# Small attention: one key tile's exponentials on VectorE, weighed last

## The chip, the cores and the metric

The kernel runs on one core of one Trainium2 chip. A time is the device time of one execution in microseconds (us). Three runs of the kernel before took 2029.22, 2029.5 and 2031.55 us, a median of 2029.5. One more execution was profiled: it took 2031.1 us, and the span of its trace is 2029.4 us. Engines: TensorE (PE, with its weight loads as PEld), VectorE (DVE), ScalarE (ACT), GpSimd (POOL), SyncE (SP).

## The reference

A network of six residual stages runs over 2048 tokens of 128 features in float32, each on the layer norm of the stage before: a top-1 mixture of experts, a small attention, the same mixture again, a top-2 mixture, a wide attention, the top-2 mixture again. Only the small attention is touched by the change. It has 16 heads of 8 features; its values are its keys:

```
k = (x @ Wk).reshape(b, t, h, s).transpose(0, 2, 1, 3)
q = (x @ Wq).reshape(b, t, h, s).transpose(0, 2, 1, 3)
v = (x @ Wk).reshape(b, t, h, s).transpose(0, 2, 1, 3)
dot = jnp.einsum('bhqd,bhkd->bhqk', q * scale, k * scale)
attn = jax.nn.softmax(dot, axis=-1)
out = jnp.einsum('bhqk,bhkd->bhqd', attn, v)
out = out.transpose(0, 2, 1, 3).reshape(b, t, e)
return out @ Wo + bo
```

With 2048 queries and keys that is 16 x 2048 x 2048 exponentials.

## The kernel before, in words

The function `attention_small` (from line 717) works in blocks. A block is one of 4 groups of 4 heads with one of 4 chunks of 512 queries, 16 blocks in all (`NI`), group by group. Within a block there are 16 key tiles of 128 keys (`NT`). For each key tile the scores of the 4 heads, transposed (keys on partitions, queries along the free axis), are made by 4 matmuls into two pairs of PSUM banks; a pair (two heads, 128x1024) is one step n of the 32 in a block (`JT`), 512 in the stage (`TOTAL`). Three pairs of banks turn in a ring (`RING`), so scores of pair n need the pair n - 3 to have been read.

ScalarE does nothing but exponentials (L948): one instruction a pair, from PSUM into one of six buffers in SBUF (`probs`). No maximum is subtracted, since a bound on the scores worked out ahead of the loop (`safe`) allows it; where it doesn't, a second, guarded copy of the VectorE and TensorE programs runs, with row maxima (L953, L1080). In the trace the unguarded one runs.

TensorE works in the order of its program. For key tile kt of block `it` it waits until both exponentials of the tile are done, gives the scores of two further pairs (L1036, three and four pairs ahead of the tile's first), and then weighs the tile (L1049): four matmuls with the values, one for each head into its 32 partitions, accumulate in one bank (`ACC`) over the 16 tiles. The values have a column of ones, so the sum of the weights comes with them. Into this run four jobs are put: `sums` of the block before at key tile 1 (spreads the sums of weights over each head's partitions), `project` of the block before at key tile 5 (times Wo), and at key tiles 8 and 12 one `row_tile` each, the projection of 512 columns of keys or queries of the next group (only in the first three groups). These share one bank (`EPI`).

VectorE, also in program order, in block `it`: `divide` of the block before (L977: reciprocal of the sums, product with the weighted values), `add_to_x` of the block before (L983), `split` of the two row tiles (L992: two instructions each, into the rounded and the remaining part), and at the end `take_weighted` (L973), the copy of the block's accumulated bank into SBUF, behind which the bank is free again. There is no planner: the order is that of the loops. No DMA runs inside the stage.

Of the kernel before, what the change touches and what calls it, by code (L numbers as in the profile page):

```python
# [19 lines left out]
ALU = mybir.AluOpType  # L20
# [696 lines left out]
def attention_small(k):  # L717
# [11 lines left out]
    TURNS = 2  # L729
    ACC, EPI = 6, 7  # L730
    TILES = 2 * NCH

    with ExitStack() as ctx:
# [179 lines left out]
        minus_max = sb("minus_max", [P, TPC])  # L913
        shift = sb("shift", [P, G, TPC, P])

        score_done, exp_done, pv_done = sem("score_done"), sem("exp_done"), sem("pv_done")
# [8 lines left out]
        def next_tiles(it):  # L925
# [3 lines left out]
            return (first, first + 1) if g + 1 < NG else ()  # L929

        def rows_for(it):

            g, qc = it // NCH, it % NCH
            return g * TILES + NCH + qc + 1
# [6 lines left out]
        @block.scalar  # L941
        def _(act):
            for n in range(TOTAL):
                act.wait_ge(score_done, n + 1)
                if n >= PROBS:
                    act.wait_ge(pv_done, (n - PROBS) // 2 + 1)
                bank = 2 * (n % RING)
                nc.scalar.activation(probs[:, n % PROBS, :, :], ps[:, bank:bank + 2, :], ACT.Exp, scale=SCALE)\  # L948
                    .then_inc(exp_done, 1)

        def dve_program(dve, guarded):
# [40 lines left out]
            def split(n):  # L992
# [7 lines left out]
                    .then_inc(rows_ready, 1)  # L1000

            for it in range(NI):
                if guarded:
                    row_maxima(it)
                elif it > 0:
                    divide(it - 1)
                    add_to_x(it - 1)
                if not guarded:
                    for n in next_tiles(it):
                        split(n)  # L1010
                take_weighted(it)
                if guarded:
# [16 lines left out]
        def pe_program(pe, guarded):  # L1029
# [19 lines left out]
            def weigh(it, kt):  # L1049
                if kt == 0 and it > 0:  # L1050
                    pe.wait_ge(acc_copied, it)
                for h in range(G):
                    n = it * JT + 2 * kt + h // 2
                    last = nc.tensor.matmul(ps[W * h:W * (h + 1), ACC, :], v_strip[:, kt, it // NCH * G + h, :],  # L1054
                                            probs[:, n % PROBS, h % 2, :], start=(kt == 0), stop=(kt == NT - 1))
                last.then_inc(pv_done, 1)

            def sums(it):


                pe.wait_ge(acc_copied, it + 1)
                nc.tensor.matmul(ps[:, EPI, :], sum_row[:], weighted[:], start=True, stop=True).then_inc(sums_done, 1)  # L1062

# [8 lines left out]
            def row_tile(n, it):  # L1072
                g, side, cols, _ = tile_of(n)
                if it >= 1:
                    pe.wait_ge(x_added, it)
                pe.wait_ge(rows_ready, n)
# [3 lines left out]
            def row_maxima(it):  # L1080
                for n in range(G * NT):
# [3 lines left out]
                    elif it > 0:  # L1085
                        pe.wait_ge(exp_done, it * JT)
                    score(ps[:, n % 2, :], it, h, kt, True).then_inc(max_score, 1)
# [13 lines left out]
            for it in range(NI):  # L1101
# [5 lines left out]
                for kt in range(NT):  # L1107
                    m = it * NT + kt

                    pe.wait_ge(exp_done, 2 * m + 2)  # L1110
                    for n in (2 * m + 3, 2 * m + 4):
                        if n < (TOTAL if not guarded else (it + 1) * JT):
                            scores(n)
                    weigh(it, kt)
                    if not guarded and it > 0 and kt == 1:
                        sums(it - 1)
                    if not guarded and it > 0 and kt == 5:
                        project(it - 1)
                    if not guarded and kt in (8, 12):
                        for n in next_tiles(it)[kt // 12:kt // 12 + 1]:  # L1120
                            row_tile(n, it)
                if guarded:
# [528 lines left out]
```

## Time and profile before

| | us |
|---|---|
| median of three runs | 2029.5 |
| the profiled execution | 2031.1 |
| its span | 2029.4 |
| TensorE busy in the span | 1844.6 |
| ScalarE busy | 1185.5 |
| VectorE busy | 1179.7 |
| GpSimd busy | 44.7 |
| the 512 exponentials of the small attention (L948), busy | 475.3 |

Busy time is a sum over the whole span, in which the stages have different limits; a stretch of its own has to be looked at for the stage in question. In the rows below a line of a timeline has the start, the duration, engine, line, operation, output and inputs, and a count where several instructions in a row are merged; in square brackets the idle time of that engine before it and what ended it. Where matmuls are merged the duration runs to the end of the last one, whose end is modelled, so the next ones may start before it. The granted clock (PEclk) is 1.00 at TensorE's 2.4 GHz and 0.50 at 1.2 GHz.

### The profile page before, as it was taken

To read this page: it belongs to the slowest core of one execution; us is meant where nothing else is said; L and a number is where in the kernel's file an instruction comes from. 1 tells how busy PE (TensorE), PEld (TensorE's weight loads), DVE (VectorE), ACT (ScalarE), POOL (GpSimd) and SP (SyncE) were. 2 spreads that over 40 slices of the span, in tenths; PEclk is the share of its full clock that TensorE was granted. 3 is DMA by queue.
4 is the path that set the end of the run, shared out by engine and by line. 5 is a ranking of instruction groups with operands and counts; after the bars stand their busy time and mean duration, and the time that the engine had idled before them with its cause. 6 is when DMAs were issued, how large, how long until landed. Compare 5 with 4: busy or idle time off the path is not lost. (4 is left out here: it accounts for less than half of the span.)

```text
span 2029.4 us, 34154 instructions
## 1 busy us (share of the span) xinstructions
PE 1844.6 (91%) x14452; PEld 780.7 (38%) x14452; DVE 1179.7 (58%) x1672; ACT 1185.5 (58%) x1379; POOL 44.7 (2%) x43
## 2 busy tenths in 40 slices
PE   2987999989888398979999999999999999999968
PEld 1862222222222186643333333333333333333336
DVE  5572222222212557747677777767676777768766
ACT  1318999999999321355555555555555555555532
POOL 2002000000000200010000000000000000000000
PEclk7999999999999699989999999999999999999979
DMA  5000000000000000100000000000000000000000
GB/s 139 1 1 2 1 1 1 1 1 1 1 1 1 1 1 16 28 1 1 1 2 1 1 1 1 2 1 2 1 1 2 1 2 1 1 1 1 1 2 21
DMA packets 21070, 12.58 MB, mean 6 GB/s; under 512 B 10928, under 2 KB 18736, under 8 KB 20912
## 3 DMA queue, kind: packets, MB, share of 16 engines
q1 hardware_dynamic: 20912, 10.32, 2.1%
q8 instruction: 118, 1.93, 0.4%
q14 instruction: 40, 0.33, 0.1%
HBM read 9.27 MB, written 1.05 MB: 5 GB/s over the span
## 5 line engine op out<-in xcount | busy, mean ns | idle before, releaser
L1350 ACT ACTIVATE s_a_probs<-banks 128x1024 f32<-128x1024 f32 x512 | 524.3, 1024 | 426.3 <-PE banks L1448 426.3
L1448 PE MATMUL banks<-s_a_q_rows,s_a_k_rows 64*64 64x512 f32 x4096 | 534.7, 592 | 2.1 <-PEq L1172 1.8
L1475 PE MATMUL banks<-s_a_probs,s_a_values 64*64 64x512 f32 x4096 | 532.8, 591 | 0.7 <-DVE s_a_weighted L1391 0.7
L1418 DVE TENSOR_TENSOR s_a_part_sum<-s_a_probs,s_a_part_sum 128x1024 f32<-128x1024 f32 x384 | 453.2, 1222 | 78.6 <-ACT s_a_probs L1350 78.6
L948 ACT ACTIVATE s_a_probs<-banks 128x1024 f32<-128x1024 f32 x512 | 475.3, 1072 | 19.6 <-PE banks L1033 19.6
L1054 PE MATMUL banks<-s_a_probs,s_a_v_strip 128*32 128x512 f32 x2048 | 274.0, 607 | 0.3 <-ACT s_a_probs L948 0.3
L1475 PEld LDWEIGHTS banks<-s_a_probs,s_a_values 64*64 64x64 f32 x4096 | 153.6, 133 | 288.5 <-issue 265.3
L1448 PEld LDWEIGHTS banks<-s_a_q_rows,s_a_k_rows 64*64 64x64 f32 x4096 | 150.3, 133 | 260.4 <-issue 248.6
L1033 PE MATMUL banks<-s_a_q_rows,s_a_k_rows 32*128 32x512 f32 x1024 | 131.0, 498 | 59.5 <-ACT s_a_probs L948 48.4
L1395 DVE RECIPROCAL s_a_inverse<-banks 128x512 f32<-128x512 f32 x32 | 107.4, 3358 | 90.3 <-PE banks L1488 90.3
L1033 PEld LDWEIGHTS banks<-s_a_q_rows,s_a_k_rows 32*128 32x128 f32 x1024 | 49.4, 182 | 274.4 <-ACT s_a_probs L948 267.4
L1418 DVE TENSOR_TENSOR s_a_part_sum<-s_a_probs 128x1024 f32<-128x1024 f32 x64 | 78.4, 1226 | 95.5 <-ACT s_a_probs L1350 95.5
L979 DVE RECIPROCAL s_a_inverse<-banks 128x512 f32<-128x512 f32 x16 | 53.7, 3358 | 61.2 <-PE banks L1062 61.2
L975 DVE COPY s_a_weighted<-banks 128x512 f32<-128x512 f32 x16 | 11.1, 692 | 108.2 <-PE banks L1054 108.2
L1054 PEld LDWEIGHTS banks<-s_a_probs,s_a_v_strip 128*32 128x32 f32 x2048 | 40.4, 108 | 64.9 <-issue 59.3
L691 PE MATMUL banks<-xn_transposed,t_w_all 128*128 128x512 f32 x128 | 63.0, 594 | 0.6 <-PEq L182 0.6
L995 DVE TENSOR_SCALAR s_a_k_rows<-banks,s_a_sign 128x512 fp32r<-128x512 f32 x12 | 9.0, 751 | 85.9 <-PE banks L1077 85.9
L1519 PE MATMUL banks<-xn_transposed,a_w_all 64*64 64x512 f32 x224 | 57.8, 589 | 0.0
L1525 PE MATMUL banks<-xn_transposed,a_w_all 64*64 64x512 f32 x224 | 57.8, 589 | 0.0
L995 DVE TENSOR_SCALAR s_a_q_rows<-banks,s_a_sign 128x512 fp32r<-128x512 f32 x12 | 9.0, 751 | 68.9 <-PE banks L1077 68.9
L673 DVE SCALAR_TENSOR_TENSOR x_tokens<-banks,s_t_weight_d,x_tokens 128x128 f32<-128x128 f32 x128 | 36.0, 345 | 14.9 <-PE banks L700 13.6
L989 DVE TENSOR_TENSOR x_tokens<-x_tokens,banks 128x512 f32<-128x512 f32 x16 | 11.0, 689 | 57.9 <-PE banks L1068 57.9
(356 smaller groups left out, 1616.4 us busy)
## 6 DMA issues: line engine op xcount, KB each, us to landing
t_w_all<-in_L_ffn_w_dram SPq DMA_DIRECT2D x1, 2048.0 KB, 9.0
x_tokens<-in_L_attn_x_dram SPq DMA_DIRECT2D x4, 256.0 KB, 4.0
t_w_all<-in_L_ffn_w_dram SPq DMA_DIRECT2D x2, 512.0 KB, 5.9
out_dram<-x_tokens SPq DMA_DIRECT2D x4, 256.0 KB, 2.3
t_b_all<-in_L_ffn_b_dram SPq DMA_DIRECT2D x1, 512.0 KB, 8.1
a_w_all<-in_L_attn_Wq_dram SPq DMA_DIRECT2D x1, 512.0 KB, 4.4
a_w_all<-in_L_attn_Wk_dram SPq DMA_DIRECT2D x1, 512.0 KB, 6.7
a_w_all<-in_L_attn_Wv_dram SPq DMA_DIRECT2D x1, 512.0 KB, 8.3
```

Of the source, the lines that this page charges most:

```text
L691: nc.tensor.matmul(ps[:, n % 4, :], w1[:, e, :], k.xnT[:, c * CH:(c + 1) * CH], start=True, stop=True).then_inc(up_done, 1)
L948: nc.scalar.activation(probs[:, n % PROBS, :, :], ps[:, bank:bank + 2, :], ACT.Exp, scale=SCALE)\
L979: nc.vector.reciprocal(inverse[:], ps[:, EPI, :]).then_inc(inverse_ready, 1)
L1033: return nc.tensor.matmul(out, k_rows[rows, g % 2, kt * P:(kt + 1) * P], q_rows[rows, g % 2, q0:q0 + CH], start=True, stop=last)
L1054: last = nc.tensor.matmul(ps[W * h:W * (h + 1), ACC, :], v_strip[:, kt, it // NCH * G + h, :], probs[:, n % PROBS, h % 2, :], start=(kt == ...
L1350: nc.scalar.activation(probs[:, n % PROBS, :, :], ps[:, bank:bank + 2, :], ACT.Exp, scale=SCALE)\
L1395: nc.vector.reciprocal(inverse[:], ps[:, EPI, :]).then_inc(inverse_ready, 1)
L1418: nc.vector.tensor_tensor(part_sum[:, j % 2, :, :], probs[:, (it * NT + j) % PROBS, :, :], other, ALU.add)\
L1448: ins = nc.tensor.matmul(ps[half(c), bank, :], k_rows[half(s), par, kt * P + D * c:kt * P + D * (c + 1)], q_rows[half(s), it % 2, :], star ...
L1475: last = nc.tensor.matmul(ps[half(s), ACC + r, :], values[half(r), pair % 2, j, half(s)], probs[half(r), n % PROBS, s, :], start=(j == 0), ...
L1519: ins = nc.tensor.matmul(ps[half(c), PROJ, :], w_all[half(r), 0, 2 * q_pair + c, :], k.xnT[half(r), q_cols], start=(turn == 0), stop=(turn ...
L1525: ins = nc.tensor.matmul(ps[half(c), EPI, :], w_all[half(r), 1, 2 * k_pair + c, :], k.xnT[half(r), k_cols], start=(turn == 0), stop=(turn ...
```

## The change

Of each block's 32 pairs, the two of key tile 0 (`OWN`) no longer go to ScalarE. VectorE reads each from PSUM (`take_scores`, one instruction that scales to the base 2 and bounds from below), which frees the banks, and then works out 2 to that power (`exponential`): rounding by adding a large constant, the fraction by subtraction, the whole part shifted into the exponent bits, a polynomial of degree 5 in the fraction by Horner's rule, and the product: nine instructions on 128x1024 each, all but one waiting for the one ahead. The results lie in buffers of their own (`own_probs`).

TensorE starts a block's accumulation with key tile 1 and weighs tile 0 after tile 15, once both results are there. At key tile 0 it waits for the two reads instead of two exponentials. The jobs between move: the row tiles to key tiles 0 and 2, `sums` to 5, `project` to 11; `sums` also waits for the add to x before it and for the split of the row tiles. VectorE's order in a block becomes: the two reads, the splits, the first polynomial, `divide`, the second polynomial, `add_to_x`, `take_weighted`.

```diff
@@ -728,6 +728,14 @@
     RING, PROBS = 3, 6
     TURNS = 2
     ACC, EPI = 6, 7
+
+    OWN = 2
+    LOG2E = 1.4426950408889634
+
+    ROUND = 1.5 * 2.0 ** 23 + 127.0
+
+    POWER = (1.0, -0.6931469670622914, 0.24022119724099184, -0.055507132775314875, 0.009675541324038583,
+             -0.0013276470688485878)
     TILES = 2 * NCH
 
     with ExitStack() as ctx:
@@ -912,6 +920,12 @@
         running_max = sb("running_max", [P, CH])
         minus_max = sb("minus_max", [P, TPC])
         shift = sb("shift", [P, G, TPC, P])
+        own_probs = sb("own_probs", [P, OWN, 2, CH])
+        power_of = sb("own_exponent", [P, OWN, 2, CH])
+        rounded = sb("own_rounded", [P, 2, CH])
+        fraction = sb("own_fraction", [P, 2, CH])
+        whole = sb("own_whole", [P, 2, CH], I32)
+        own_taken, own_step, own_ready = sem("own_scores_taken"), sem("own_step"), sem("own_probs_ready")
 
         score_done, exp_done, pv_done = sem("score_done"), sem("exp_done"), sem("pv_done")
         acc_copied, sums_done, inverse_ready, attended_ready, out_done, x_added = (
@@ -928,6 +942,14 @@
             first = (g + 1) * TILES + 2 * qc
             return (first, first + 1) if g + 1 < NG else ()
 
+        def weighed_by(it, kt):
+
+            return it * NT + (kt if kt else NT)
+
+        def exps_by(it, kt):
+
+            return it * (JT - OWN) + 2 * kt
+
         def rows_for(it):
 
             g, qc = it // NCH, it % NCH
@@ -941,9 +963,14 @@
         @block.scalar
         def _(act):
             for n in range(TOTAL):
+                if n % JT < OWN:
+                    continue
                 act.wait_ge(score_done, n + 1)
-                if n >= PROBS:
-                    act.wait_ge(pv_done, (n - PROBS) // 2 + 1)
+                before = n - PROBS
+                if before >= 0 and before % JT < OWN:
+                    before -= PROBS
+                if before >= 0:
+                    act.wait_ge(pv_done, weighed_by(before // JT, before % JT // 2))
                 bank = 2 * (n % RING)
                 nc.scalar.activation(probs[:, n % PROBS, :, :], ps[:, bank:bank + 2, :], ACT.Exp, scale=SCALE)\
                     .then_inc(exp_done, 1)
@@ -999,15 +1026,49 @@
                                                in1=rows.bitcast(F32), op0=ALU.mult, op1=ALU.add)\
                     .then_inc(rows_ready, 1)
 
+            def step(ins):
+                steps[0] += 1
+                ins.then_inc(own_step, 1)
+                dve.wait_ge(own_step, steps[0])
+
+            def take_scores(it):
+                for n in range(OWN):
+                    bank = 2 * ((it * JT + n) % RING)
+                    dve.wait_ge(score_done, it * JT + n + 1)
+                    nc.vector.tensor_scalar(power_of[:, n, :, :], ps[:, bank:bank + 2, :], SCALE * LOG2E, -126.0,
+                                            ALU.mult, ALU.max).then_inc(own_taken, 1)
+
+            def exponential(it, n):
+
+                dve.wait_ge(own_taken, it * OWN + n + 1)
+                step(nc.vector.tensor_scalar(rounded[:], power_of[:, n, :, :], ROUND, None, ALU.add))
+                step(nc.vector.scalar_tensor_tensor(out=fraction[:], in0=rounded[:], scalar=ROUND,
+                                                    in1=power_of[:, n, :, :], op0=ALU.subtract, op1=ALU.subtract))
+                nc.vector.tensor_scalar(whole[:], rounded[:].bitcast(I32), 23, None, ALU.logical_shift_left)
+                poly = own_probs[:, n, :, :]
+                step(nc.vector.tensor_scalar(poly, fraction[:], POWER[5], POWER[4], ALU.mult, ALU.add))
+                for more in (0.0, POWER[3], POWER[2], POWER[1]):
+                    step(nc.vector.scalar_tensor_tensor(out=poly, in0=poly, scalar=more, in1=fraction[:],
+                                                        op0=ALU.add, op1=ALU.mult))
+                nc.vector.scalar_tensor_tensor(out=poly, in0=poly, scalar=POWER[0],
+                                               in1=whole[:].bitcast(F32), op0=ALU.add, op1=ALU.mult)\
+                    .then_inc(own_ready, 1)
+                dve.wait_ge(own_ready, it * OWN + n + 1)
+
+            steps = [0]
             for it in range(NI):
                 if guarded:
                     row_maxima(it)
-                elif it > 0:
-                    divide(it - 1)
-                    add_to_x(it - 1)
+                take_scores(it)
                 if not guarded:
                     for n in next_tiles(it):
                         split(n)
+                exponential(it, 0)
+                if not guarded and it > 0:
+                    divide(it - 1)
+                exponential(it, 1)
+                if not guarded and it > 0:
+                    add_to_x(it - 1)
                 take_weighted(it)
                 if guarded:
                     divide(it)
@@ -1047,18 +1108,26 @@
                 ins.then_inc(score_done, 1)
 
             def weigh(it, kt):
-                if kt == 0 and it > 0:
+                if kt == 1 and it > 0:
                     pe.wait_ge(acc_copied, it)
+                if kt == 0:
+                    pe.wait_ge(own_ready, (it + 1) * OWN)
                 for h in range(G):
                     n = it * JT + 2 * kt + h // 2
+                    weights = probs[:, n % PROBS, h % 2, :] if kt else own_probs[:, h // 2, h % 2, :]
                     last = nc.tensor.matmul(ps[W * h:W * (h + 1), ACC, :], v_strip[:, kt, it // NCH * G + h, :],
-                                            probs[:, n % PROBS, h % 2, :], start=(kt == 0), stop=(kt == NT - 1))
+                                            weights, start=(kt == 1), stop=(kt == 0))
                 last.then_inc(pv_done, 1)
 
             def sums(it):
 
-
                 pe.wait_ge(acc_copied, it + 1)
+                if it > 0:
+                    pe.wait_ge(x_added, it)
+                if not guarded:
+                    made = next_tiles(it + 1)
+                    if made:
+                        pe.wait_ge(rows_ready, made[-1] + 1)
                 nc.tensor.matmul(ps[:, EPI, :], sum_row[:], weighted[:], start=True, stop=True).then_inc(sums_done, 1)
 
             def project(it):
@@ -1071,8 +1140,9 @@
 
             def row_tile(n, it):
                 g, side, cols, _ = tile_of(n)
-                if it >= 1:
-                    pe.wait_ge(x_added, it)
+                done = it if guarded else it - 1
+                if done >= 1:
+                    pe.wait_ge(x_added, done)
                 pe.wait_ge(rows_ready, n)
                 nc.tensor.matmul(ps[:, EPI, :], w_copies[:, side, g, :], k.xnT[:, cols], start=True, stop=True)\
                     .then_inc(projected, 1)
...
@@ -1107,18 +1177,23 @@
                 for kt in range(NT):
                     m = it * NT + kt
 
-                    pe.wait_ge(exp_done, 2 * m + 2)
+                    if kt == 0:
+                        pe.wait_ge(own_taken, (it + 1) * OWN)
+                    else:
+                        pe.wait_ge(exp_done, exps_by(it, kt))
                     for n in (2 * m + 3, 2 * m + 4):
                         if n < (TOTAL if not guarded else (it + 1) * JT):
                             scores(n)
-                    weigh(it, kt)
-                    if not guarded and it > 0 and kt == 1:
+                    if kt > 0:
+                        weigh(it, kt)
+                    if not guarded and kt in (0, 2):
+                        for n in next_tiles(it)[kt // 2:kt // 2 + 1]:
+                            row_tile(n, it)
+                    if not guarded and it > 0 and kt == 5:
                         sums(it - 1)
-                    if not guarded and it > 0 and kt == 5:
+                    if not guarded and it > 0 and kt == 11:
                         project(it - 1)
-                    if not guarded and kt in (8, 12):
-                        for n in next_tiles(it)[kt // 12:kt // 12 + 1]:
-                            row_tile(n, it)
+                weigh(it, 0)
                 if guarded:
                     sums(it)
                     project(it)
```

## Rows read from the trace of the kernel before

**Rows 1.** Stretches: length; busy PE, PEld, DVE, ACT, POOL (instructions); clock; DMA share; GB/s.

```profile
170.38:667.40 497.02, 441.37 (x3271) 115.90 (x3271) 118.20 (x109) 475.50 (x513) 4.55 (x1) 0.99 0.00 1
```

**Rows 2.** The same view: one block of group 1, one of the last group.

```profile
359.53:390.65 31.12, 28.05 (x206) 7.43 (x206) 8.43 (x8) 29.76 (x33) 0.00 (x0) 1.00 0.00 1
576.41:606.63 30.22, 26.08 (x202) 6.84 (x202) 5.43 (x4) 29.54 (x34) 0.00 (x0) 1.00 0.01 1
```

**Rows 3.** Timeline of all engines across one block and its end.

```profile
340.81 0.51 PE L1033 MATMUL banks<-s_a_q_rows,s_a_k_rows 32*128 32x512 f32 x4
...
341.35 5.61 ACT L948 ACTIVATE s_a_probs<-banks 128x1024 f32<-128x1024 f32 x6 [0.36 <-PE banks L1033]
...
345.69 1.12 PE L1077 MATMUL banks<-xn_transposed,s_a_w_copies 128*128 128x512 f32 x2
...
346.75 0.50 PE L1033 MATMUL banks<-s_a_q_rows,s_a_k_rows 32*128 32x512 f32 x4
346.85 0.75 DVE L995 TENSOR_SCALAR s_a_k_rows<-banks,s_a_sign 128x512 fp32r<-128x512 f32 x1 [5.25 <-PE banks L1077]
...
355.05 9.27 ACT L948 ACTIVATE s_a_probs<-banks 128x1024 f32<-128x1024 f32 x10 [0.33 <-PE banks L1033]
...
358.40 1.06 PE L1054 MATMUL banks<-s_a_probs,s_a_v_strip 128*32 128x512 f32 x8
359.53 0.69 DVE L975 COPY s_a_weighted<-banks 128x512 f32<-128x512 f32 x1 [3.37 <-PE banks L1054]
```

**Rows 4.** Timeline of VectorE: the first block's copy, and a block of the last group.

```profile
203.96 0.69 DVE L975 COPY s_a_weighted<-banks 128x512 f32<-128x512 f32 x1 [3.37 <-PE banks L1054]
...
576.41 0.69 DVE L975 COPY s_a_weighted<-banks 128x512 f32<-128x512 f32 x1 [17.05 <-PE banks L1054]
581.10 3.36 DVE L979 RECIPROCAL s_a_inverse<-banks 128x512 f32<-128x512 f32 x1 [4.00 <-PE banks L1062]
584.49 0.69 DVE L981 TENSOR_TENSOR s_a_attended<-s_a_weighted,s_a_inverse 128x512 f32<-128x512 f32 x1
```

**Rows 5.** Groups of VectorE's instructions in the span (line, names, shapes, count, busy us, mean ns).

```profile
L1418 DVE TENSOR_TENSOR s_a_part_sum<-s_a_probs,s_a_part_sum 128x1024 f32<-128x1024 f32 x384 | 453.2, 1222 | 78.6 <-ACT s_a_probs L1350 78.6
...
L464 DVE TENSOR_SCALAR s_t_onehot_a<-s_t_slot_row_a,slot_of_row 128x512 fp32r<-128x512 f32 x64 | 27.1, 484 | 3.8 <-PE banks L505 2.5 <-PE banks L567 1.2
...
L240 DVE SCALAR_TENSOR_TENSOR s_ln_shift_a<-s_ln_mean_var_a,s_ln_rstd_a 128x16 f32<-128x16 f32 x3 | 0.5, 176 | 0.1
```

**Rows 6.** Busy time in stretches around falls and a rise of TensorE's clock; columns as in rows 1.

```profile
141.70:142.40 0.70, 0.64 (x4) 0.42 (x4) 0.00 (x0) 0.00 (x1) 0.00 (x0) 1.00 0.00 0
142.40:143.10 0.70, 0.01 (x1) 0.00 (x0) 0.65 (x3) 0.00 (x0) 0.00 (x0) 1.00 0.00 0
143.10:145.00 1.90, 0.00 (x0) 0.00 (x0) 1.35 (x6) 0.00 (x0) 0.00 (x0) 0.51 0.00 0
...
170.40:177.20 6.80, 5.20 (x26) 1.45 (x30) 0.00 (x0) 5.52 (x7) 0.69 (x1) 0.50 0.01 2
177.30:184.00 6.70, 5.86 (x52) 1.39 (x48) 0.00 (x0) 6.70 (x9) 3.77 (x1) 1.00 0.00 0
...
668.60:672.10 3.50, 0.00 (x0) 0.00 (x0) 3.46 (x2) 0.00 (x0) 0.00 (x0) 1.00 0.00 0
672.20:672.70 0.50, 0.00 (x1) 0.00 (x1) 0.45 (x1) 0.00 (x0) 0.00 (x0) 0.50 0.00 0
```

**Rows 7.** Timeline of all engines at the start of the stage.

```profile
170.38 1.21 PE L1033 MATMUL banks<-s_a_q_rows,s_a_k_rows 32*128 32x512 f32 x6 [5.03 <-issue]
171.20 4.76 ACT L948 ACTIVATE s_a_probs<-banks 128x1024 f32<-128x1024 f32 x5 [0.63 <-PE banks L1033]
...
173.19 0.80 PE L1033 MATMUL banks<-s_a_q_rows,s_a_k_rows 32*128 32x512 f32 x4 [1.60 <-ACT s_a_probs L948]
...
173.92 1.94 PE L1054 MATMUL banks<-s_a_probs,s_a_v_strip 128*32 128x512 f32 x8
...
175.78 0.80 PE L1033 MATMUL banks<-s_a_q_rows,s_a_k_rows 32*128 32x512 f32 x4
```

More of the change, by code:

```diff
@@ L1085, in row_maxima @@
                     elif it > 0:
-                        pe.wait_ge(exp_done, it * JT)
+                        pe.wait_ge(exp_done, it * (JT - OWN))
                     score(ps[:, n % 2, :], it, h, kt, True).then_inc(max_score, 1)
```

## The prediction

> **What bounds the kernel now.** I first cut the span into stages. The small attention takes 497.0 of the 2029.4 us, and ScalarE is busy for 475.5 of them [rows 1]; nothing in the change touches another stage. Then I looked at one block of 512 queries (16 key tiles, 32 exponentials of 128x1024). From the copy of its weighted sums at 359.53 to the next one's at 390.65 a block is 31.1 us; of these ScalarE is busy 29.76, TensorE 28.05, VectorE 8.43 [rows 2, 3]. In the last head group, without the projections of the next group's rows, copies stand 30.22 us apart (576.41 to 606.63) [rows 2, 4]. Third, the timeline: ten exponentials in a run last 9.27 us and six 5.61, so one costs 0.915 us, and 32 cost 29.28 [rows 3]. The rest of the block is breaks. When TensorE does an extra job (sum row, output projection, a row tile: 1.06 us each) behind its scores and weighing, ScalarE runs dry, idles 0.33 us, and loses the 0.13 us that the last instruction of a run outlasts its slot (5.61 - 5 x 0.915 = 1.04): 0.46 a break. Four breaks give 31.1, the last group's two give 30.2: both as measured. So ScalarE sets the pace, TensorE is a tenth behind, VectorE has some 23 us free.
>
> **What is removed.** Two of 32 exponentials a block: 1.83 us. One of the four breaks goes as well: the first row tile now stands at key tile 0, which no longer weighs anything, and 0.44 us of scores with 1.06 us of row tile fit under the 1.62 us that TensorE waits there for exponentials anyway. Best case 2.3 us a block.
>
> **What VectorE gets.** Per block two reads of a score pair from PSUM, and twice a chain of nine instructions on 128x1024: six with two tensors, three with one. Nothing of this shape with an immediate scalar is in this stage. Two-tensor arithmetic on 128x1024 takes 1222 ns in the wide attention; scalar_tensor_tensor with an immediate has a fixed part of about 0.16 us (176 ns for 16 columns) [rows 5], so 1.23 us each. A read from PSUM: the copy of 512 columns takes 0.69 [rows 3], i.e. about 0.16 and one column a cycle of 1.04 ns; 1.23 us for 1024. One-tensor arithmetic within SBUF does 512 columns in 484 ns [rows 5], two columns per 1.04 ns and 0.22 us; with 0.16 us fixed that is 0.69 us for 1024, and 1.23 if an instruction doesn't get the double rate (the integer shift is the doubtful one: no row shows a large one). I take 0.69, the nearer row. Each step waits for the one before; such a link costs 0.03 us (581.10 + 3.36 to 584.49 [rows 4]). One chain: 6 x 1.23 + 3 x 0.69 + 9 x 0.03 = 9.7 us (10.2 with a slow shift, 11.3 with three slow ones).
>
> **The new cycle at the end of a block.** This decides. The tile that VectorE computes is weighed last, then VectorE copies the sums, and only behind that copy, in its own order, takes the next block's two pairs; and TensorE's scores for pair 3 need the banks of pairs 0 and 1. Let E be the end of a block's last exponential. TensorE: scores (0.44), weighing of tile 15 (1.0), weighing of tile 0 from E+1.48; the copy starts 1.13 later (358.40 to 359.53 [rows 3]), E+2.61; 0.69 for it, 0.04, and 2 x 1.23 for the two reads: E+5.8. ScalarE has just one pair (number 2) to work on meanwhile. Before, pairs followed without a gap. So pair 3 starts at E+5.8+0.06+0.54 (a signal, estimated from the 0.03 to 0.1 between other engines; scores to exponential, 340.81 to 341.35 [rows 3]) = E+6.4 instead of about E+0.8: 5.6 us lost, against 2.3 saved. Even with free polynomials a block is 30 x 0.915 + 5.6 + 1.4 = 34.4 us, in the last group 34.0.
>
> **VectorE's own chain.** Let D be the end of the two reads. With row tiles, VectorE splits both before it begins the first polynomial. The second is issued after key tile 2's weighing, at about D+4.95; its first split follows 1.16 later (345.69 to 346.85), two splits take 1.54: D+7.65. Then 9.7, reciprocal and product 4.1 (the sums at key tile 5 are there by D+12), 9.7: D+31.15. The project at key tile 11, near D+22, needs the product at D+21.5: met, barely. From there 0.06 to the weighing of tile 0, 1.13, 0.69, 2.45, 0.1 in links: 35.6 us, and the add to x falls beside the weighing. That exceeds ScalarE's 34.4, so VectorE is the bound there by 1.2 us; in the last group there are no splits and its chain (about 31 us) is covered.
>
> **The clock.** At every boundary TensorE idles 3.3 us, from the end of tile 0's weighing to the next scores, and where VectorE is late also 1.2 us just before it. The granted clock fell from 1.00 to 0.50 (2.4 to 1.2 GHz) after 3.7 us of idleness at 672.2, but also at 143.1, after 0.7 us [rows 6]; idleness of 3.3 us beside thin work is thus likely to bring it down. The Trainium skill (TensorE: Matmul & The Clock Gate, What's actually happening) ties the low level to the engine having been idle; taken strictly, a fully idle stretch, the broken gaps here would keep 2.4 GHz and the sum would be the first rival's. The fall at 143.1, soon after matmuls, does not bear the strict reading out. At the stage's start it came back nearly 7 us after the first scores, which were followed by a pause of 1.6 us [rows 6, 7]. That start is at 1.2 GHz and prices it: scores 0.73 instead of 0.44, a weighing 1.86 instead of 1.0, scores to exponential 0.82 instead of 0.54 [rows 7]. I let the low clock last about 5 us past D, less than there, since TensorE is busy at once. Then: scores to D+0.79, row tile (1.06 scaled like the weighing: 1.97, an estimate) to 2.76, next scores to 3.49, weighing to 5.35, then full clock: scores, weighing to 6.79, second row tile, splits from 7.95 to D+9.5. That is 1.85 us more for VectorE's chain (37.4 us) and as much for ScalarE's (36.2). In the last group, without row tiles, pair 7 starts at D+5.11 instead of 4.26: 34.8 us.
>
> **The sum.** Blocks 1 to 11: 37.4 - 31.1 = 6.3, times 11: 69. Last four: 34.8 - 30.2 = 4.6, times 4: 18.4. Block 0: it began at 1.2 GHz before, too (scores at 170.38, copy at 203.96 [rows 4, 7]); reads end at 173.7, pair 3 starts 0.9 later, 28 x 0.915 + 1.04 to its last exponential's end, one break and 1.2 us of low clock, copy 2.6 after that: 205.5, or 1.5 more. The end of the stage is as before. In all 89 us. On the profiled execution's 2031.1 us that is 2120; on the median of 2029.5 it is 2118.5. I say 2120.
>
> **Rivals.**
> 1. The clock stays at 2.4 GHz across the boundaries. Blocks 1 to 11 then take 35.6 (11 x 4.5 = 50), the last four 34.0 (15), block 0 is the same: +66, 2096 us. For it: 3.3 us is less than the 3.7 us before the fall at 672.2. Against: the fall at 143.1.
> 2. VectorE's one-tensor instructions run at the single rate. Shift alone: 2 x 0.54 x 11 = 12 more, 2132 us; all three: 36 more, 2156. The last group hides both. For it: no row of a large shift, or of this immediate form. Against: 484 ns for 512 columns.
> 3. Faster: the boundary costs nothing, because VectorE takes the two pairs while TensorE still has scores to give, and the freed 2.3 us a block come through: 16 x 2.3 = 37 us, 1993. It decides from the point where the reads end no later than E+0.8. For it: scores of pairs 0 to 2 are done early, and VectorE is 73% free today. Against: the read stands behind the copy in VectorE's program, and the copy behind the weighing of tile 0, which stands behind E.
> 4. VectorE's chain shorter than priced, so that ScalarE's cycle with the clock's loss (36.2) holds: 13 us less, 2107. Inside the range.
>
> That the polynomial path isn't run at all could only come from the guarded branch; its row maxima don't occur in the trace, and the test for it is untouched.
>
> **Chances.** Forecast (2110 to 2126, boundary, VectorE and clock together, with rival 4 beside it) 0.58; rival 1 0.18; rival 2 0.20, mostly the shift; rival 3 0.03; anything else 0.01. The range of 2088 to 2148 takes in rival 1 and the slow shift and leaves out three slow instructions and the gain. Faster by over 0.2% (about what a measurement of this kernel can tell) 0.03, within 0.2% 0.01, slower 0.96.
>
> **What would show it.** In the changed kernel's trace: exponentials on ScalarE 480 and not 512, at the same 0.915; once a block an idle time of ScalarE of 4 to 5 us before pair 3, released by TensorE, which waited for VectorE's read; copies of the sums 37.4 us apart, 34.8 at the end; VectorE some 30 us busy a block; granted clock of the stage well under 0.99, with low stretches right behind each boundary; TensorE's weighing of tile 0 released by VectorE in blocks 1 to 11, by nobody in the last group. An idle time under 1 us before pair 3 would make the forecast wrong in its main step, a clock of 1.00 in its third; copies over 38.5 us apart would say that VectorE's instructions are dearer.

## The result and the profile after

The changed kernel takes 2110.5 us (median of four runs, 2109.0 to 2111.0) where the kernel before, run beside it, takes 2029.4: a ratio of 1.0396, with a 95% interval of 1.0378 to 1.0414. The change costs 81 us. The forecast was 2120.

The profiled execution took 2111.0 us with a span of 2109.3, 79.9 more than before. All of it lies in the small attention: the last copy of weighted sums starts at 746.71 instead of 666.65, 80.1 later. (The stage's first scores came 1.0 earlier in this execution, at 169.34 instead of 170.38, so the stage itself is 81.1 longer.) The page's costliest groups, and those of VectorE's new instructions in the stage (line, names, shapes, count, busy us, mean ns, idle time before them):

```profile
L975 ACT ACTIVATE s_a_probs<-banks 128x1024 f32<-128x1024 f32 x480 | 451.0, 1056 | 124.2 <-PE banks L1094 124.0
...
L1051 DVE SCALAR_TENSOR_TENSOR s_a_own_probs<-s_a_own_probs,s_a_own_fraction 128x1024 f32<-128x1024 f32 x128 | 156.8, 1225 | 4.4
...
L1038 DVE TENSOR_SCALAR s_a_own_exponent<-banks 128x1024 f32<-128x1024 f32 x32 | 37.5, 1214 | 2.2 <-PE banks L1094 2.2
...
L1047 DVE TENSOR_SCALAR s_a_own_whole<-s_a_own_rounded 128x1024 int32<-128x1024 int32 x32 | 22.2, 694 | 1.1
...
L1044 DVE TENSOR_SCALAR s_a_own_rounded<-s_a_own_exponent 128x1024 f32<-128x1024 f32 x32 | 21.9, 685 | 0.0
...
L1118 PE MATMUL banks<-s_a_own_probs,s_a_v_strip 128*32 128x512 f32 x128 | 16.9, 601 | 6.7 <-DVE s_a_own_probs L1053 6.7
```

ScalarE has 32 exponentials fewer and 24.3 us less to do (475.3 before), but it now idles 124 us ahead of them, nearly always for scores (L1094). The copies show how this spreads: the first one, the twelfth and the sixteenth, in VectorE's timeline (start, duration, engine, line, operation; idle time before it in brackets).

```profile
205.04 0.69 DVE L1002 COPY s_a_weighted<-banks 128x512 f32<-128x512 f32 x1 [3.54 <-PE banks L1118]
...
609.66 0.69 DVE L1002 COPY s_a_weighted<-banks 128x512 f32<-128x512 f32 x1 [0.47 <-PE banks L1118]
...
746.71 0.69 DVE L1002 COPY s_a_weighted<-banks 128x512 f32<-128x512 f32 x1 [4.28 <-PE banks L1118]
```

Blocks 1 to 11 take (609.66 - 205.04) / 11 = 36.78 us each, and the last four 34.26; the trace of before has 31.11 and 30.12 for the same means, in line with [rows 2, 4]. The first copy is 1.1 later, at the end of a first block that took 2.1 longer from its first scores on. So 1.1 + 62.4 (11 x 5.67) + 16.6 (4 x 4.145) = 80.1 us, all found. The bracket of the twelfth copy says more than its length: VectorE waits 0.47 us for the weighing of tile 0 there and 4.28 in the last block. In blocks 1 to 11 VectorE comes to the copy only just in time, in the last group it has time to spare.

The stage as a whole, one block with row tiles and one of the last group (length; busy PE, PEld, DVE, ACT, POOL with instructions; clock; DMA share; GB/s), the answer to [rows 1, 2]:

```profile
169.30:748.30 579.00, 475.02 (x3272) 123.28 (x3272) 450.41 (x429) 451.21 (x481) 4.54 (x1) 0.92 0.00 1
351.60:388.30 36.70, 30.35 (x206) 7.90 (x206) 29.19 (x29) 28.24 (x30) 0.00 (x0) 0.91 0.00 1
678.78:712.96 34.18, 27.33 (x202) 7.09 (x202) 26.18 (x24) 28.13 (x30) 0.00 (x0) 0.95 0.00 1
```

No engine is busy for more than 83% of such a block, and the clock's mean fell from 0.99 to 0.92. Where the time goes is seen at the end of a block, in the timeline of all engines:

```profile
312.98 1.02 ACT L975 ACTIVATE s_a_probs<-banks 128x1024 f32<-128x1024 f32 x1 [0.64 <-PE banks L1094]
...
313.22 1.23 DVE L1053 SCALAR_TENSOR_TENSOR s_a_own_probs<-s_a_own_probs,s_a_own_whole 128x1024 f32<-128x1024 f32 x1
...
314.50 1.06 PE L1118 MATMUL banks<-s_a_own_probs,s_a_v_strip 128*32 128x512 f32 x8 [0.60 <-DVE s_a_own_probs L1053]
315.63 0.69 DVE L1002 COPY s_a_weighted<-banks 128x512 f32<-128x512 f32 x1 [0.47 <-PE banks L1118]
316.24 2.35 DVE L1038 TENSOR_SCALAR s_a_own_exponent<-banks 128x1024 f32<-128x1024 f32 x2
...
318.64 0.70 PE L1094 MATMUL banks<-s_a_q_rows,s_a_k_rows 32*128 32x512 f32 x4 [3.08 <-DVE s_a_own_exponent L1038]
...
319.37 1.94 ACT L975 ACTIVATE s_a_probs<-banks 128x1024 f32<-128x1024 f32 x2 [5.37 <-PE banks L1094]
```

It is read from the bottom up. Pair 3's exponential starts at 319.37, after 5.37 us of nothing, because its scores started at 318.64; these waited for VectorE's two reads, these stood behind the copy, the copy behind the weighing of tile 0, and that behind the last step of the second polynomial. The block's last exponential had ended at 312.34; between there and 319.37 ScalarE had one to work on, pair 2 (312.98).

### The profile page after: what moved, and what is told of

Same layout as the page of the kernel before. It is cut to its first block and busy times, and to the rows that moved or that the text cites. A ratio compares the mean times of both kernels' runs of the same rounds, so it can differ in the third digit from the quotient of the medians.

```text
span 2109.3 us, 34455 instructions
## 1 busy us (share of the span) xinstructions
PE 1876.0 (89%) x14452; PEld 786.9 (37%) x14452; DVE 1511.5 (72%) x1992; ACT 1161.3 (55%) x1347; POOL 44.7 (2%) x43
## 5 line engine op out<-in xcount | busy, mean ns | idle before, releaser
L1425 ACT ACTIVATE s_a_probs<-banks 128x1024 f32<-128x1024 f32 x512 | 524.4, 1024 | 426.1 <-PE banks L1523 426.1
L975 ACT ACTIVATE s_a_probs<-banks 128x1024 f32<-128x1024 f32 x480 | 451.0, 1056 | 124.2 <-PE banks L1094 124.0
L1118 PE MATMUL banks<-s_a_probs,s_a_v_strip 128*32 128x512 f32 x1920 | 270.9, 638 | 0.3 <-ACT s_a_probs L975 0.3
L1094 PE MATMUL banks<-s_a_q_rows,s_a_k_rows 32*128 32x512 f32 x1024 | 141.0, 538 | 101.1 <-DVE s_a_own_exponent L1038 48.2
L1094 PEld LDWEIGHTS banks<-s_a_q_rows,s_a_k_rows 32*128 32x128 f32 x1024 | 52.8, 196 | 333.1 <-ACT s_a_probs L975 263.5
L1051 DVE SCALAR_TENSOR_TENSOR s_a_own_probs<-s_a_own_probs,s_a_own_fraction 128x1024 f32<-128x1024 f32 x128 | 156.8, 1225 | 4.4
L1493 DVE TENSOR_TENSOR s_a_part_sum<-s_a_probs 128x1024 f32<-128x1024 f32 x64 | 78.4, 1225 | 95.3 <-ACT s_a_probs L1425 95.3
L1118 PEld LDWEIGHTS banks<-s_a_probs,s_a_v_strip 128*32 128x32 f32 x1920 | 38.8, 111 | 64.7 <-issue 63.4
L673 DVE SCALAR_TENSOR_TENSOR x_tokens<-banks,s_t_weight_c,x_tokens 128x128 f32<-128x128 f32 x128 | 36.0, 344 | 12.5 <-PE banks L700 11.5
L1571 PEld LDWEIGHTS banks<-a_wp_all,s_a_attended 128*128 128x128 f32 x256 | 31.8, 195 | 30.3 <-issue 25.2
L1429 ACT ACTIVATE s_a_q_rows<-banks 128x512 f32<-128x512 f32 x31 | 18.5, 597 | 44.3 <-PE banks L1594 44.3
```

The source lines that it names most:

```text
L673: last = nc.vector.scalar_tensor_tensor(out=k.x[:, t, :], in0=ps[:, 4 + n % 3, i * P:(i + 1) * P], scalar=weight[:, t, e:e + 1], in1=k.x[: ...
L1051: step(nc.vector.scalar_tensor_tensor(out=poly, in0=poly, scalar=more, in1=fraction[:], op0=ALU.add, op1=ALU.mult))
L1094: return nc.tensor.matmul(out, k_rows[rows, g % 2, kt * P:(kt + 1) * P], q_rows[rows, g % 2, q0:q0 + CH], start=True, stop=last)
L1493: nc.vector.tensor_tensor(part_sum[:, j % 2, :, :], probs[:, (it * NT + j) % PROBS, :, :], other, ALU.add)\
```

## The experiments

The theory had three parts: a hand-over at the end of each block, VectorE's arithmetic beside it, and the clock that falls in the gap. Its rivals were that the arithmetic alone is the price, or the order of the weighing. The first three experiments are a square: arithmetic taken away, reads moved ahead, and both.

**One step for the polynomial.** VectorE still reads the two pairs and writes the tile's weights, in one instruction each instead of nine; the exponential itself is left out.

```diff
 def exponential(it, n):
     dve.wait_ge(own_taken, it * OWN + n + 1)
-    step(nc.vector.tensor_scalar(rounded[:], power_of[:, n, :, :], ROUND, None, ALU.add))
...
+    nc.vector.tensor_scalar(own_probs[:, n, :, :], power_of[:, n, :, :], 1.0, None, ALU.mult)\
         .then_inc(own_ready, 1)
```

> The polynomial is left out: VectorE copies the scaled score into the buffer of the weights by one instruction on 128x1024 instead of nine, so the weights of tile 0 are wrong and everything else is as in the changed kernel. Theory (the boundary chain weighing, copy, two reads, scores costs most, VectorE's arithmetic only about 0.7 us in each of blocks 1 to 11, by which the weighing of tile 0 now starts after ScalarE's last exponential allows it): 8 us less than the changed kernel, about 2102 us, with copies still 36 us apart and ScalarE still idle for over 5 us before pair 3. Rival (VectorE's arithmetic is what costs): with 17 us of it a block gone the time falls to 2029 or below, towards 2000.

Measured: 2101.2 us, ratio to the kernel before 1.0355 (1.0337 to 1.0372). Blocks 1 to 11 take 35.71 us instead of 36.78, the last four 34.56 instead of 34.26. The clock fell at all 15 boundaries here too. Eight of nine instructions on two pairs a block are gone, and nine of 81 us with them. The timeline at the end of a block:

```profile
311.82 1.04 PE L1108 MATMUL banks<-s_a_own_probs,s_a_v_strip 128*32 128x512 f32 x8
...
312.93 0.69 DVE L1002 COPY s_a_weighted<-banks 128x512 f32<-128x512 f32 x1 [6.84 <-PE banks L1108]
313.54 2.35 DVE L1038 TENSOR_SCALAR s_a_own_exponent<-banks 128x1024 f32<-128x1024 f32 x2
...
315.94 0.80 PE L1084 MATMUL banks<-s_a_q_rows,s_a_k_rows 32*128 32x512 f32 x4 [3.08 <-DVE s_a_own_exponent L1038]
...
316.77 1.94 ACT L975 ACTIVATE s_a_probs<-banks 128x1024 f32<-128x1024 f32 x2 [4.67 <-PE banks L1084]
```

VectorE now idles 6.84 us before the copy, nobody waits for the tile's weights, and yet TensorE's 3.08 us are the same to the hundredth and ScalarE's idle time is 4.67. The hand-over alone, with the low clock that follows it, holds a block at 35.7.

**Reads ahead of the copy.** All the arithmetic stays; in VectorE's program the next block's two reads come before the copy of the sums.

```diff
-    take_scores(it)
+    if guarded or it == 0:
+        take_scores(it)
...
+    if not guarded and it + 1 < NI:
+        take_scores(it + 1)
     take_weighted(it)
```

> The changed kernel with nothing left out; only VectorE takes the next block's two pairs ahead of the copy of the weighted sums. Theory (both chains matter, the boundary in all blocks, VectorE's own in blocks 1 to 11): in the last group, where VectorE has room, the block falls by the 3.4 us that pair 3 no longer waits; in blocks 1 to 11 VectorE's polynomial ends too late, and only the 1.1 us go by which the reads no longer wait for the weighing: 4 x 3.4 + 11 x 1.1 = 25 us less than the changed kernel, about 2085 us, down to 2073 if TensorE's shorter pause leaves the clock up. Rival (with the reads first the whole loss is gone, as it was with the polynomial left out): about 2031.

Measured: 2074.5 us, ratio 1.0220 (1.0204 to 1.0235); 34.89 us in blocks 1 to 11, 30.79 in the last four. That is 10 us less than the 2085 expected: the last group gave back what was expected, blocks 1 to 11 gave 1.9 us each where 1.1 was. The 2073 named for a clock that stays up lies close, but the clock did not stay up. In the timeline the two reads now run while TensorE weighs:

```profile
305.09 1.06 PE L1121 MATMUL banks<-s_a_own_probs,s_a_v_strip 128*32 128x512 f32 x8 [0.62 <-DVE s_a_own_probs L1053]
305.68 2.35 DVE L1038 TENSOR_SCALAR s_a_own_exponent<-banks 128x1024 f32<-128x1024 f32 x2
...
308.08 0.51 PE L1097 MATMUL banks<-s_a_q_rows,s_a_k_rows 32*128 32x512 f32 x4 [1.92 <-DVE s_a_own_exponent L1038]
...
308.62 1.94 ACT L975 ACTIVATE s_a_probs<-banks 128x1024 f32<-128x1024 f32 x2 [4.03 <-PE banks L1097]
```

The last group, where VectorE has time, is back to within 0.7 us of before. In blocks 1 to 11 the reads come only when the second polynomial is through, and ScalarE still idles 4.03 us: there VectorE's chain decides. There the clock still fell to 0.50, at 11 of the 15 boundaries (here from 308.7 to 312.1), but for 6.8 us at only three of them and for 3.4 at the others. At the remaining four boundaries TensorE doesn't pause, and it stayed up.

**Both.** The one step of the first experiment and the order of the second.

> As the kernel with one instruction in place of nine (weights of tile 0 wrong), and VectorE takes the next block's two pairs ahead of the copy of the weighted sums, not behind it. Theory: the second read ends 1.85 us after the last exponential, the scores of pair 3 wait only for the weighing of tile 0 (2.5 us after it), and of the 5.6 us lost at a boundary 2.3 stay; TensorE no longer idles for 3 us there, so the clock stays at 2.4 GHz. A block is 27.45 + 2.3 + 1.4 = 31.1 us, in the last group 30.6: about 2032 us (2025 to 2040), the changed kernel's whole loss gone. Rival (the order of copy and reads doesn't matter): same as the kernel with one instruction alone, about 2102.

Measured: 2030.9 us, ratio 1.0004 (0.9995 to 1.0014), the same as before. Blocks take 30.90 and 30.36 us. Seen alone, the arithmetic is worth 9 us (2110.5 to 2101.2) and the order 36 (to 2074.5); together they are worth 80. That is the mark of two chains side by side: taking one away uncovers the other. With the reads behind the copy the arithmetic costs 36.78 - 35.71 = 1.07 us a block, with the reads ahead 34.89 - 30.90 = 3.99. The second figure holds a share of the clock, which still fell with the reads alone moved and stayed at 1.00 at all 15 boundaries with both.

It shows a second thing: 30 exponentials instead of 32 gained nothing even here. The timeline at a block's end:

```profile
357.94 1.03 ACT L975 ACTIVATE s_a_probs<-banks 128x1024 f32<-128x1024 f32 x1 [0.63 <-PE banks L1087]
358.68 1.04 PE L1111 MATMUL banks<-s_a_own_probs,s_a_v_strip 128*32 128x512 f32 x8
...
359.65 0.51 PE L1087 MATMUL banks<-s_a_q_rows,s_a_k_rows 32*128 32x512 f32 x4
359.79 0.69 DVE L1002 COPY s_a_weighted<-banks 128x512 f32<-128x512 f32 x1 [0.66 <-PE banks L1111]
...
360.19 1.94 ACT L975 ACTIVATE s_a_probs<-banks 128x1024 f32<-128x1024 f32 x2 [1.22 <-PE banks L1087]
```

Pair 3's scores (359.65) now follow the weighing of tile 0 without a gap, since they stand behind two weighings in TensorE's order, and ScalarE has run out by then: 0.63 and 1.22 us idle there. Over the stage its idle time before exponentials is 45.8 us against 19.6 before, 26 more; the 32 exponentials saved are 32 x 0.915 = 29. The saving turned into waiting for TensorE. (The version below in which ScalarE keeps tile 0 takes just as long for a block with all 32 exponentials on ScalarE.)

**The gap filled.** Three matmuls whose result nobody uses, behind the weighing of tile 0, keep TensorE at work until the scores are released. (They also wait for the add to x, whose bank they write.)

```diff
     weigh(it, 0)
+    if not guarded and it + 1 < NI:
...
+        for _ in range(3):
+            nc.tensor.matmul(ps[:, EPI, :], w_copies[:, 0, 0, :], k.xnT[:, 0:CH], start=True, stop=True)
```

> The changed kernel with three spare 128x512 matmuls behind each weighing of tile 0, into the bank that is free there; their results are overwritten. They take 1.06 us each at 2.4 GHz and fill the 3.1 us in which TensorE idles. Theory (the clock falls because of that gap and costs 1 to 1.9 us in each block): the granted clock of the stage stays at 1.00, 1.2 us less in each of blocks 1 to 11, 0.5 in the last group: 16 us less than the changed kernel, about 2094. Rival (the gap's clock costs nothing, since VectorE's chain or ScalarE hide it): 2110 to 2113, the spare work at most added.

Measured: 2086.5 us, ratio 1.0280 (1.0263 to 1.0297): 24 us less than the changed kernel, where 16 were expected, for three added matmuls at each of 15 boundaries. Blocks take 34.87 (1.91 less) and 33.68 (0.58 less). In the changed kernel, then in this one, the granted clock on both sides of the reads' end (columns as above):

```profile
315.60:318.60 3.00, 0.00 (x0) 0.00 (x0) 2.96 (x3) 0.00 (x0) 0.00 (x0) 1.00 0.00 0
318.70:322.10 3.40, 3.40 (x14) 1.02 (x18) 0.72 (x1) 1.94 (x2) 0.00 (x0) 0.51 0.00 0
322.30:330.00 7.70, 7.21 (x54) 1.69 (x50) 4.74 (x7) 7.37 (x9) 0.00 (x0) 1.00 0.00 0
...
354.60:359.60 5.00, 4.99 (x18) 1.29 (x18) 1.50 (x2) 3.35 (x4) 0.00 (x0) 0.50 0.01 3
359.90:366.00 6.10, 5.66 (x46) 1.51 (x42) 3.42 (x5) 5.26 (x7) 0.00 (x0) 1.00 0.00 0
```

```profile
309.20:312.10 2.90, 2.67 (x6) 0.89 (x6) 2.90 (x3) 0.00 (x0) 0.00 (x0) 1.00 0.00 0
312.20:318.00 5.80, 5.41 (x32) 1.46 (x32) 1.50 (x2) 5.28 (x6) 0.00 (x0) 1.00 0.00 0
```

At the two ends shown the changed kernel's clock is at 1.2 GHz for 3.4 and 5 us just after the gap, when TensorE is busy without a pause; with the gap filled it stays at 2.4. That holds for all 15 boundaries; the clock fell once in these blocks, at 594.8, away from any boundary. ScalarE still idles at the boundary in this kernel, 103.7 us over the stage: the clock is a part of the price, the hand-over and VectorE's arithmetic together are the larger one.

**ScalarE keeps tile 0.** The order of the change (tile 0 weighed last, the row tiles and the epilogue's jobs moved) with all 32 exponentials on ScalarE and no VectorE arithmetic.

```diff
+                if n % JT < OWN:
...
+                    nc.scalar.activation(own_probs[:, it % 2, n % JT, :, :], ps[:, bank:bank + 2, :], ACT.Exp,
+                                         scale=SCALE).then_inc(exp_done, 1)
                     continue
...
-                take_scores(it)
```

> The order of the changed kernel alone: tile 0 weighed last, the four jobs at key tiles 0, 2, 5 and 11, but ScalarE works out tile 0's exponentials (into two buffers of their own in turn), VectorE none. Theory (the loss comes through VectorE's reads at the boundary, not from weighing last): 32 exponentials, three breaks of 0.46 and one more where two weighings follow each other: the same 31.1 us a block as before, 2029 us within 6. Rival (weighing last and the moved jobs cost by themselves): 1 to 2.5 us a block more, 2045 to 2070.

Measured: 2029.2 us, ratio 0.9997 (0.9987 to 1.0006); blocks of 30.90 and 30.36 us. Weighing the tile last and moving the jobs costs nothing; ScalarE works through the boundary, seven exponentials in a run:

```profile
357.26 1.99 ACT L967 ACTIVATE s_a_own_probs<-banks 128x1024 f32<-128x1024 f32 x2
358.79 1.04 PE L1082 MATMUL banks<-s_a_own_probs,s_a_v_strip 128*32 128x512 f32 x8
359.07 6.84 ACT L975 ACTIVATE s_a_probs<-banks 128x1024 f32<-128x1024 f32 x7
```

These blocks are as long, to the hundredth, as those of the version with both changes, which has two exponentials fewer. From pair 2's scores to pair 3's TensorE takes 2.29 us in both (357.47 to 359.76 here, 357.36 to 359.65 there), and behind them pair 3 starts. So the 0.2 us that a block is shorter than before comes from the new order of TensorE's work, and the two exponentials taken off ScalarE gave nothing.

**A version that interleaves.** Since the order was the trouble, this one keeps the polynomial and rearranges around it: the chain runs once on both pairs (128x2048, nine steps), and divide, add and splits stand between its steps, where their inputs are ready; the reads come ahead of the copy; tile 0 is weighed in the next block's first turn; pair 3's scores go out before the weighing of tile 15, each behind a wait for its own bank's read alone. The core of the diff:

```diff
+                if not guarded and it + 1 < NI:
+                    take_scores(it + 1)
                 take_weighted(it)
...
+                    if kt == NT - 1:
+                        ahead += (2 * m + 5,)
...
                     if kt > 0:
...
                         weigh(it, kt)
+                    elif it > 0:
+                        weigh(it - 1, 0)
```

> A version with nothing left out: both pairs' polynomial in one chain of nine instructions on 128x2048 (17.6 us instead of 19.2), the divide, the add to x and the two splits put between its steps; the next block's pairs read ahead of the copy; tile 0 weighed in the next block's key tile 0, behind the scores of pair 4, where nothing else is weighed; at key tiles 15 and 0 TensorE gives each pair's scores as soon as its own bank is free, those of pair 3 ahead of weighing tile 15; jobs at key tiles 2, 5, 8 and 11. Theory: nothing of the boundary is left but 0.7 us (pair 2 needs the bank of pair 31), VectorE needs 28.1 us a block plus 1.9 of waits: 30 x 0.915 + 0.7 + 4 x 0.46 = 30.0 us a block, 29.1 in the last group, against 31.1 and 30.2: 16 us less than the kernel before, about 2014 (2008 to 2022). Rival (VectorE, now busy nine tenths of the block, is late at one of its hand-overs): a wait of 1 us or more a block, 2029 or above.

Measured: 2020.7 us, ratio 0.9953 (0.9940 to 0.9967): faster than both kernels, by about 9.5 us on the one before, within the 2008 to 2022 expected though not its 2014. Blocks take 30.46 and 29.32. One block's end in the timeline, and a block's busy time:

```profile
295.71 6.79 ACT L973 ACTIVATE s_a_probs<-banks 128x1024 f32<-128x1024 f32 x7 [0.59 <-PE banks L1102]
297.14 1.06 PE L1126 MATMUL banks<-s_a_own_probs,s_a_v_strip 128*32 128x512 f32 x8
298.27 0.69 DVE L1000 COPY s_a_weighted<-banks 128x512 f32<-128x512 f32 x1 [1.74 <-PE banks L1126]
299.02 1.06 PE L1126 MATMUL banks<-s_a_probs,s_a_v_strip 128*32 128x512 f32 x8 [0.38 <-DVE s_a_weighted L1000]
...
303.04 5.61 ACT L973 ACTIVATE s_a_probs<-banks 128x1024 f32<-128x1024 f32 x6 [0.55 <-PE banks L1102]
```

```profile
293.30:323.80 30.50, 28.30 (x206) 7.72 (x207) 27.79 (x20) 28.22 (x31) 0.00 (x0) 1.00 0.00 1
```

ScalarE runs across the boundary and the clock stays up. Three engines now lie within half a microsecond of each other, 27.8 to 28.3 us of 30.5. The profiled execution took 2022.3 us, 8.3 more than expected. Its copies show 0.46 a block in blocks 1 to 11 (5.0 us) and 0.2 in each of the last four (0.9), and the first copy is 2.9 later than in the kernel before, 1.3 of it because the stage began later (171.66 against 170.38). A part of the 0.46 may be a wait that I had not priced: tile 1's weighing at 299.02 waits 0.38 us for the copy to free the bank of the sums. Whether that reaches ScalarE was not tried.

## Why the forecast came out 9 us too long

**The new cycle at the end of a block** held. ScalarE's idle time ahead of pair 3 was 5.4 us in the block shown, where the forecast's list named 4 to 5 and its working 5.6 lost; the releases were the named ones. In the last group, where VectorE is in time, the reads end 5.4 us after the block's last exponential (forecast 5.8), as the timeline of all engines has it: that exponential ends at 710.49, the reads at 715.91.

```profile
705.80 4.69 ACT L975 ACTIVATE s_a_probs<-banks 128x1024 f32<-128x1024 f32 x5 [0.37 <-PE banks L1094]
...
713.57 2.34 DVE L1038 TENSOR_SCALAR s_a_own_exponent<-banks 128x1024 f32<-128x1024 f32 x2
...
716.51 1.94 ACT L975 ACTIVATE s_a_probs<-banks 128x1024 f32<-128x1024 f32 x2 [4.36 <-PE banks L1094]
```

Putting the reads ahead there took 3.5 us off a block (34.26 to 30.79).

**VectorE's own chain** held in kind and was sized too long, and that is the step that failed. Both ends of it are in the trace: from the end of one block's reads (D = 318.59) to the next one's (354.56) it is VectorE's own work with waits only for the row tiles and the weighing of tile 0. One polynomial took 327.23 to 336.80, 9.57 us instead of 9.7; reciprocal and product up to the next step 4.00 instead of 4.1; from the start of the copy to the end of the reads 2.96 instead of 3.24 (0.69, 2.45 and 0.1 in links), because an instruction that depends on nothing starts before the one ahead of it has ended (the read at 316.24, 0.61 after a copy of 0.69, and two reads in 2.35). That is 0.26 + 0.1 + 0.28 = 0.64 us a block, and 37.4 - 0.64 is 36.8, the measured mean. Eleven blocks make 7 of the 9 us. In the last group, which ScalarE's cycle sets as forecast (the weighing of tile 0 waits for nobody there: 11 waits of 0.60 us are all of the 6.7 us in the group of L1118), the earlier end of the reads (0.3, by the 33.68 us of the filled gap against 34.0) and a cheaper clock (0.27) account for the 0.5 us a block, 2 us in all. Block 0's copy was 1.1 later, forecast 1.5, but that is luck: the block itself took 2.1 longer, and the stage happened to begin 1.0 earlier than in the trace of before (in the traces here it begins anywhere from 168.7 to 172.0).

**The clock** fell as forecast, after each of the 15 boundaries between blocks, and its mean price was nearly the estimate: 1.91 against 1.85 us in blocks 1 to 11, 0.58 against 0.85 in the last group. That the means agree so well is partly luck: by the 34.87 us of the filled gap single blocks paid from 1.1 to 2.5 us. The clock lay at 1.2 GHz for 3.4 us at six of the boundaries and for 6.8 at nine. It was the short stretch where the clock fell after the next scores had begun (from 318.8 at the first of the two ends shown above, scores at 318.64), the long one where it fell while TensorE still waited, at the latest with the first scores (from 352.9 at the second, scores at 354.61). Of blocks 1 to 11 the three behind a short stretch took 35.9 to 36.0 us, the eight behind a long one 36.7 to 37.4. At the two ends shown the first polynomial began 8.64 and 9.37 us after the reads' end, where the forecast was 9.5, and the blocks took 35.97 and 36.70. The prediction weighed the Trainium skill's account (TensorE: Matmul & The Clock Gate, What's actually happening) in a strict reading by which these gaps would leave the clock up; the 3.08 us gap did not. The section "HAM oscillation — how this bites in real kernels" of that page tells of a loop in which a wait in every turn puts each next burst of matmuls at the lower level, and this trace agrees with that, 15 times of 15, with waits of 3.1 us.

**What is removed** was not to be had as such. The prediction's best case of 2.3 us a block assumed that TensorE has time enough; with the boundary mended (the third experiment) blocks are 0.2 us shorter than before, and the kernel in which ScalarE keeps tile 0 has those 0.2 us too.

**The rivals.** The clock that stays up (2096, worked out from the median of before; from the profiled execution, as the 2120 was, it is 2097) fell by the windows. The filled gap is that case built: 2086.5, where 2096 less the oversized terms (11 x 0.64 + 4 x 0.3) is 2088. The single rate fell by the groups: the shift took 694 ns and the other one-tensor instructions 685. The Trainium skill (VectorE: DVE Perf Modes, The perf-mode tier table) gives `tensor_scalar` on fp32 in SBUF twice the rate of `tensor_tensor`; 685 against the 1225 ns of the two-tensor form used here agrees with that. The shift, on int32, ran at the faster rate too. Rival 4 (VectorE's chain short enough that ScalarE's cycle, 36.2, holds) is the side to which the error lies, but it fell too: without the polynomial ScalarE's cycle is 35.71, and VectorE's chain is still 1.07 us a block longer. The gain of rival 3 fell: the reads end 5.4 us after the block's last exponential or later, not 0.8.

## What to carry to other kernels

Work that is moved to an engine with time to spare has to be placed in that engine's order, too: what decides is what stands ahead of the read that frees a buffer, not the engine's busy share. Where a change makes two chains of nearly the same length, an experiment that removes one shows only the difference of the two; remove both before pricing either. And where the engine that feeds the pacing one is only a tenth behind it, taking work off the pacing one can come back whole as waiting, as here.

## What the runs showed of the hardware

TensorE's granted clock fell at all 15 boundaries of the changed kernel, where TensorE had no matmul for 3.1 us; with three spare matmuls in that gap it stayed at 2.4 GHz at all 15. With a pause of 1.92 us (reads ahead of the copy) it still fell, at 11 boundaries. It fell up to 1.7 us before the next scores or up to 2.3 us after them. The low stretch then lasted one of two times, 6.8 us where it began before the scores or with them and 3.4 where it began after, at every one of the 41 falls at the boundaries of the changed kernel and of the first two experiments. What decides when the clock falls stays open.

In the first block of the last version a one-tensor instruction of VectorE took 5.46 us instead of 1.22, as the later blocks have it (timeline, all engines at the stage's start, then one instruction of a later block):

```profile
177.40 5.41 POOL L958 TENSOR_TENSOR x_tokens<-x_tokens,a_bo_all 128x2048 f32<-128x2048 f32 x1 [7.29 <-issue]
178.43 5.46 DVE L1053 TENSOR_SCALAR s_a_own_rounded<-s_a_own_rounded 128x2048 int32<-128x2048 int32 x1
...
306.68 1.22 DVE L1053 TENSOR_SCALAR s_a_own_rounded<-s_a_own_rounded 128x2048 int32<-128x2048 int32 x1
```

It ran beside GpSimd's only large addition in the stage and ended about one microsecond after it; GpSimd's took 5.41 us there and 4.54 in the changed kernel. Whether the one held up the other was not tried.
